# Splitting tile t+2 before the scattered stores, with the casts and first normalization in the first heads of a tile

## The chip, the cores and the metric

The kernel runs on one core of one Trainium2 chip. The metric is the device time of one execution in microseconds (us), here the median of repeated runs. The engines are named as in the profile: PE is TensorE, ACT is ScalarE, DVE is VectorE, POOL is GpSimd, and SP issues most of the DMAs.

## The reference, cut to what matters

```python
x = x + tanh(g_xattn) * gamma * attention(layernorm(x), ctx, ctx)     # 32 x 64 rows of 256
    # 8 heads of 8 channels; qk = q^T k * 8**-0.5, [256, 256] per head; softmax over keys; times v
h = layernorm(x)
logits = h @ router_weight.T + router_bias                            # 16 experts
top_val, top_idx = top_k(logits, 4);  w = softmax(top_val)
out = sum over the 4 experts of  w * ( ((up + 1) * gate * sigmoid(1.702 * gate)) @ down + down_bias )
    # gate, up = the two halves of h @ gate_up + bias, clipped at 7
x = x + tanh(g_ffn) * out
```

## The kernel before, in words

The 2048 rows are 16 tiles of 128 rows. A tile holds two batch items, so 16 pairs of item and head, called heads here and counted by `at` = 0 to 15 in the code. The program has three stages: attention and routing, a loop over 79 blocks of expert work, and the final sums.

The first stage is a software pipeline written out by hand. `steps` (line 218) calls each engine's `body` for t = -2 to 20, and a step of one engine works on several tiles at once: `s.on(lag)` and `s.tile(lag)` mean tile t - lag. In step t the engines do this:

- PE takes the scores of tile t (`score`, line 872) and, 27 heads later, the transposed scores (`score_T`, line 865) and the products with v (`value_product`, line 846). Both score banks have two buffers: PE waits at head g for DVE's maximum of head g - 2 and for ACT's exponential two heads earlier.
- DVE takes the maximum of every score bank (line 691) and between them, each at a fixed `at`, the two layer norms, the reciprocals of the softmax sums (line 741, heads 10 and 11) and the routing (lines 629 to 671). Its last routing result, `slots` (line 671, head 7), releases the scattered stores.
- ACT takes the exponentials (line 540) and in between casts and copies.
- The layer-normed tile t + 2 (`qf`) and the context tile (`kr`) are split into three bf16 parts each, so that products of bf16 parts carry float32 accuracy. ACT casts the first part (K1 line 549, Q1 line 552), POOL subtracts it (lines 484 and 490), ACT casts the second (K2 line 555, Q2 line 558), POOL subtracts again, which leaves the third (lines 494 and 496). DVE makes `qf` (line 734) from statistics (lines 710, 714, 723) and from POOL's reciprocal root (`rstd`, line 445). After line 496 `split_ready` lets SP load the parts into the stack that PE reads one step later (line 297, 12 DMAs a tile).
- POOL also makes, from DVE's 16 maxima of tile t - 1, two bf16 parts (`max_parts`, lines 454 and 455); PE transposes them at head 2 (line 927). It issues the four scattered stores of tile t - 5 (line 462, one for each chosen expert), and adds the attention result to x (lines 505 and 506).

Every engine takes its instructions in order. POOL's order in a step t is: `max_parts`, both `rstd`, store 0, line 484, store 1, line 490, line 494, line 496, stores 2 and 3, lines 505 and 506. From step 17 on (`tail`) the four stores are issued together; there is no splitting from step 14 on. The semaphores are the waits in the code: for example

```python
pool.wait_ge(S["k1_ready"], u + 1)     # before line 484: ACT's cast K1
pool.wait_ge(S["q2_ready"], u + 1)     # before line 496: ACT's cast Q2
pe.wait_ge(S["mpart_ready"], u + 1)    # before line 927, head 2
```

Of the kernel before, what the change touches and what calls it, by code (L numbers as in the profile page):

```python
# [22 lines left out]
ALU = mybir.AluOpType  # L23
# [9 lines left out]
TOPK = 4  # L33
# [6 lines left out]
def flamingo_gated_kernel(nc, x, ctx_in, g_xattn, g_ffn, gamma, router_w, router_b,  # L40
# [6 lines left out]
    NT = TOK // P  # L47
# [23 lines left out]
    with ExitStack() as stack:  # L71
# [17 lines left out]
        ctx = area[:, 0:1024].rearrange("p (s l) -> p s l", s=4)  # L89
# [314 lines left out]
        def _(pool):  # L404
# [52 lines left out]
            def scatter_rows(s, choices):  # L457

                u, uh, r = s.tile(5)
                pool.wait_ge(S["route2"], u + 1)  # L460
                for k in choices:
                    nc.gpsimd.indirect_dma_start(out=xd, out_offset=IndexOnAxis(slots[:, r, k:k + 1], 0),  # L462
                                                 in_=pay[:, r], in_offset=None).then_inc(sc_out[r], 16)

            def body(s):
                t = None if s.loop else 2 * s.half + s.odd

                tail = not s.loop and t > NT
# [4 lines left out]
                if s.on(-2):  # L473
                    u, uh, r = s.tile(-2)
                    rstd(rs1, u, r, S["var1"], S["rstd1"])
                if s.on(4):
                    u, uh, r = s.tile(4)
                    rstd(rs2, u, r, S["var2"], S["rstd2"])
                if s.on(5):
                    scatter_rows(s, range(TOPK) if tail else (0,))  # L480
                if s.on(-2):
                    u, uh, r = s.tile(-2)
                    pool.wait_ge(S["k1_ready"], u + 1)
                    nc.gpsimd.tensor_tensor(kr[:], ctx[:, u % 4], parts[:, r, K1], ALU.subtract).then_inc(S["kr_ready"], 1)
                if s.on(5) and not tail:
                    scatter_rows(s, (1,))
# [4 lines left out]
                if s.on(-2):  # L491
                    u, uh, r = s.tile(-2)
                    pool.wait_ge(S["k2_ready"], u + 1)
                    nc.gpsimd.tensor_tensor(parts[:, r, K3], kr[:], parts[:, r, K2], ALU.subtract)
                    pool.wait_ge(S["q2_ready"], u + 1)
                    nc.gpsimd.tensor_tensor(parts[:, r, Q3], qf[:], parts[:, r, Q2], ALU.subtract).then_inc(S["split_ready"], 1)
                if s.on(5) and not tail:
                    scatter_rows(s, (2, 3))
# [23 lines left out]
        def _(act_e):  # L522
            def body(s):
# [7 lines left out]
                if True:  # L531
                    for at in range(PAIRS):
# [8 lines left out]
                        if s.on(-2):  # L541

                            u, uh, r = s.tile(-2)
                            if at == 7:
                                act_e.wait_ge(ctx_in[u % 4], 16 * (u // 4 + 1))
                                if u >= 2:
                                    act_e.wait_ge(stk_in[(u - 2) % 4], 16 * 12 * ((u - 2) // 4 + 1))
                                wait(act_e, s, S["split_ready"], u)
                                nc.scalar.copy(parts[:, r, K1], ctx[:, u % 4]).then_inc(S["k1_ready"], 1)
                            if at == 10:  # L550
                                act_e.wait_ge(S["q_ready"], u + 1)
                                nc.scalar.copy(parts[:, r, Q1], qf[:]).then_inc(S["q1_ready"], 1)
                            if at == 11:
                                act_e.wait_ge(S["kr_ready"], u + 1)
                                nc.scalar.copy(parts[:, r, K2], kr[:]).then_inc(S["k2_ready"], 1)
                            if at == 13:
# [67 lines left out]
        def _(dve):  # L624
# [48 lines left out]
            def body(s):  # L673
# [9 lines left out]
                for at in range(PAIRS):  # L683
# [18 lines left out]
                    if s.on(-2) and at == 2:  # L702
# [8 lines left out]
                    if s.on(-2) and at == 3:  # L711
# [8 lines left out]
                    if s.on(-2) and at == 5:  # L720
# [9 lines left out]
                    if s.on(-2) and at == 9:  # L730
# [306 lines left out]
```

## Time and profile before

| | |
|---|---|
| runs | 638.93, 637.48, 653.54 us; median 638.93 |
| the profiled execution | 637.03 us, of which the span from first to last instruction is 635.2 |
| busy share of the span | PE 77%, DVE 76%, ACT 43%, POOL 38% |
| mean granted TensorE clock | 0.881 of full speed |
| first 45 us | start: first tiles, no transposed scores yet |
| 45 to 277 us | attention steps; 92.75 to 276.85 us with the scattered stores as well |
| 277 to 345 us | last step, tail and tables |
| 345 to 602 us | the expert blocks, PE busy 248 of 257 us |
| 602 to 635 us | the last sums |

Times in the rows are us from the start of the span unless marked ns. A group of matmuls of one line is one row. A bracket at the end of a row gives how long the engine was idle before it and what ended that. The granted clock (PEclk) is the mean of a stretch, in which the clock was at one of two levels, 2.4 GHz (1.00) or 1.2 GHz (0.50).

### The profile page before, as it was taken

To read this page: it belongs to the slowest core of one execution; us is meant where nothing else is said; L and a number is where in the kernel's file an instruction comes from. 1 tells how busy PE (TensorE), PEld (TensorE's weight loads), DVE (VectorE), ACT (ScalarE), POOL (GpSimd) and SP (SyncE) were. 2 spreads that over 40 slices of the span, in tenths; PEclk is the share of its full clock that TensorE was granted. 3 is DMA by queue.
4 is the path that set the end of the run, shared out by engine and by line. 5 is a ranking of instruction groups with operands and counts; after the bars stand their busy time and mean duration, and the time that the engine had idled before them with its cause. 6 is when DMAs were issued, how large, how long until landed. Compare 5 with 4: busy or idle time off the path is not lost.

```text
span 635.2 us, 13206 instructions
## 1 busy us (share of the span) xinstructions
PE 489.9 (77%) x3188; PEld 231.5 (36%) x3189; DVE 482.7 (76%) x1291; ACT 271.0 (43%) x626; POOL 241.6 (38%) x331
## 2 busy tenths in 40 slices
PE   0578778877877878788614899999999999999500
PEld 0122222222222222233202466666566656666300
DVE  4677878999887888796435578878878877887578
ACT  2137766566556665567500333333333333333200
POOL 8322334565446555436435033333333333333300
PEclk9999977899787786799955899999999999999855
DMA  2578555545555545456552222222322222231099
GB/s 78 145 219 256 180 161 158 166 142 155 161 165 156 156 145 163 112 173 194 168 206 82 68 87 85 81 78 80 88 82 78 83 79 86 85 93 59 2 337 324
DMA packets 84635, 86.05 MB, mean 135 GB/s; under 512 B 11353, under 2 KB 74864, under 8 KB 84592
## 3 DMA queue, kind: packets, MB, share of 16 engines
q1 hardware_dynamic: 76640, 67.95, 36.6%
q0 software_dynamic: 6864, 17.32, 7.7%
q8 instruction: 21, 0.34, 0.2%
q10 hardware_dynamic: 1088, 0.26, 0.2%
q14 instruction: 22, 0.18, 0.1%
HBM read 46.68 MB, written 27.93 MB: 117 GB/s over the span
## 4 chain that ended last, share of the span: by engine, by line
PE 54%; DVE 14%; DMA 8%; POOL 7%; issue 7%; SPq 7%; ACT 2%; DVEq 0%; POOLq 0%; ACTq 0%
PE bank L978 20%; PE bank L997 10%; PE bank L859 8%; PE bank L869 7%; DVE mx L691 5%; SPq L297 4%; DVE xs L832 3%; POOL xd L462 3%; DMA att_raw<-area 3%; PE bank L988 3%; PE bank L1007 3%; DMA area<-yd 1%; DMA work<-att_raw 1%; ACT work L540 1%; PE bank L946 1%
## 5 line engine op out<-in xcount | busy, mean ns | idle before, releaser
L691 DVE TENSOR_REDUCE mx<-bank 128x2 f32<-128x512 f32 x256 | 172.2, 680 | 45.2 <-PE bank L876 43.7
L540 ACT ACTIVATE work<-bank 128x512 f32<-128x512 f32 x256 | 150.0, 600 | 95.9 <-PE bank L869 91.7
L978 PE MATMUL bank<-wgu,work 128*128 x316 | 150.6, 599 | 2.3 <-ACT work L607 1.5
L515 POOL DMA_INDIRECT yd<-work,idxc x79 | 77.6, 983 | 179.3 <-DVE work L815 173.3
L869 PE MATMUL bank<-area 64*128 64x256 bf16 x512 | 110.3, 311 | 31.1 <-DVE mx L691 24.0
L876 PE MATMUL bank<-area 62*128 62x256 bf16 x512 | 117.0, 327 | 9.5 <-DMA area<-work 6.2
L859 PE MATMUL bank<-work 128*32 128x256 f32 x1024 | 98.2, 462 | 0.3
L997 PE MATMUL bank<-wdn,work 128*128 x316 | 81.7, 381 | 2.1 <-ACT work L619 2.1
L869 PEld LDWEIGHTS bank<-area 64*128 64x128 bf16 x512 | 33.6, 99 | 127.1 <-ACT work L540 91.2
L607 ACT COPY work<-bank 128x256 f32<-128x256 f32 x79 | 29.5, 373 | 101.9 <-PE bank L988 101.9
L805 DVE TENSOR_TENSOR work<-bank,area 128x512 f32<-128x512 f32 x79 | 54.6, 692 | 22.6 <-PE bank L978 19.5
L462 POOL DMA_INDIRECT xd<-pay,slots x64 | 64.4, 1007 | 19.0 <-issue 12.6
L978 PEld LDWEIGHTS bank<-wgu,work 128*128 128x128 f32 x316 | 54.1, 191 | 43.4 <-issue 41.6
L613 ACT ACTIVATE work<-work 128x256 f32<-128x256 f32 x79 | 34.7, 440 | 62.3 <-DVE work L807 62.3
L997 PEld LDWEIGHTS bank<-wdn,work 128*128 128x128 f32 x316 | 53.9, 190 | 7.4 <-issue 3.3
L445 POOL TENSOR_TENSOR rs<-rs,minus_half 128x1 f32<-128x1 f32 x32 | 17.8, 557 | 100.2 <-DVE rs L723 70.4
L741 DVE RECIPROCAL work<-work 128x128 f32<-128x128 f32 x32 | 29.7, 936 | 16.0 <-DMA work<-att_raw 16.0
L876 PEld LDWEIGHTS bank<-area 62*128 62x128 bf16 x512 | 32.9, 102 | 22.5 <-DVE mx L691 13.8
L988 PEld LDWEIGHTS bank<-ident,work 128*128 128x128 f32 x158 | 22.4, 142 | 43.3 <-issue 43.3
L821 DVE SCALAR_TENSOR_TENSOR work<-work 128x256 f32<-128x256 f32 x79 | 33.5, 425 | 2.7
L818 DVE TENSOR_TENSOR work<-work 128x256 f32<-128x256 f32 x79 | 33.5, 424 | 2.4 <-ACT work L613 1.5
L815 DVE TENSOR_TENSOR work<-bank,area 128x256 f32<-128x256 f32 x79 | 33.1, 418 | 2.4 <-PE bank L997 2.4
(135 smaller groups left out, 521.5 us busy)
## 6 DMA issues: line engine op xcount, KB each, us to landing
area<-work SPq DMA_DIRECT2D x192, 64.0 KB
work<-xd SPq DMA_DIRECT2D x79, 136.0 KB, 2.2
wgu<-in_L_ffn_gate_up_proj SPq DMA_DIRECT2D x16, 512.0 KB, 4.1
area<-yd SPq DMA_DIRECT2D x16, 512.0 KB, 8.3
wdn<-in_L_ffn_down_proj SPq DMA_DIRECT2D x16, 256.0 KB, 4.4
att_raw<-area SPq DMA_DIRECT2D x16, 256.0 KB, 2.7
work<-att_raw SPq DMA_DIRECT2D x64, 64.0 KB
area<-_L_ffn_gate_up_proj_bias SPq DMA_DIRECT2D x8, 512.0 KB, 6.6
```

The lines of the kernel that those rows point to most:

```text
L462: nc.gpsimd.indirect_dma_start(out=xd, out_offset=IndexOnAxis(slots[:, r, k:k + 1], 0), in_=pay[:, r], in_offset=None).then_inc(sc_out[r], 16)
L515: nc.gpsimd.indirect_dma_start(out=yd, out_offset=IndexOnAxis(idxc[:, slot:slot + 1], 0), in_=ysb[:, slot], in_offset=None, bounds_check=T ...
L540: nc.scalar.activation(prob[:, n % HEADS], ST[n % 2][:], ACT.Exp, scale=SCALE).then_inc(S["exp_ready"], 1)
L613: nc.scalar.activation(glu[:, slot % 2], gub[:, slot % 2, :, 0], ACT.Sigmoid, scale=ALPHA).then_inc(S["sig_ready"], 1)
L691: nc.vector.tensor_reduce(mx[:, t % 2, to:to + 2], S1[at % 2][:].rearrange("p (c l) -> p c l", c=2), AX.X, ALU.max).then_inc(S["max_ready" ...
L805: link(nc.vector.tensor_tensor(gub[:, slot % 2].rearrange("p f two -> p (f two)"), GU[slot % 2][:], bias_gu[:, e], ALU.add))
L859: ins = nc.tensor.matmul(PV[32 * strip:32 * (strip + 1), b * L:(b + 1) * L], vt_flat[:, u % 2, c, at:at + 4 * DH], prob[:, n % HEADS, c * ...
L869: return nc.tensor.matmul(ST[n % 2][:, c * L:(c + 1) * L], stk[lo:lo + 64, u % 4, 1, h, c * P:(c + 1) * P], stk[lo:lo + 64, u % 4, 0, h], ...
L876: return nc.tensor.matmul(S1[g % 2][:, c * L:(c + 1) * L], stk[lo:lo + MROW, u % 4, 0, h, c * P:(c + 1) * P], stk[lo:lo + MROW, u % 4, 1, ...
L978: ins = nc.tensor.matmul(GU[slot % 2][:], xT[:, slot % 2, c * P:(c + 1) * P], wgu[:, e, c], start=(c == 0), stop=(c == HC - 1))
L988: ins = nc.tensor.transpose(XTB[:, c * P:(c + 1) * P], xt[:, slot, c * P:(c + 1) * P], ident[:])
L997: ins = nc.tensor.matmul(YB[slot % 2][:, 0:H], actT[:, slot % 2, c * P:(c + 1) * P], wdn[:, e, c], start=(c == 0), stop=(c == HC - 1))
```

## The change: POOL's order in a step, and the place of the casts and the first layer norm

In POOL's step all four subtractions now stand ahead of the stores, and the four stores are issued together in every step. ACT's casts K1, K2, Q1, Q2 move from heads 7, 11, 10, 13 to heads 0, 2, 6, 8. DVE's statistics of tile t + 2 move from heads 2, 3, 5 to heads 1, 2, 3, and `qf` from head 9 to head 5. No instruction is added or removed.

```diff
             def body(s):
...
-                tail = not s.loop and t > NT
...
                 if s.on(-2):
                     u, uh, r = s.tile(-2)
+                    pool.wait_ge(S["k1_ready"], u + 1)
+                    nc.gpsimd.tensor_tensor(kr[:], ctx[:, u % 4], parts[:, r, K1], ALU.subtract).then_inc(S["kr_ready"], 1)
                     rstd(rs1, u, r, S["var1"], S["rstd1"])
+                    pool.wait_ge(S["k2_ready"], u + 1)
+                    nc.gpsimd.tensor_tensor(parts[:, r, K3], kr[:], parts[:, r, K2], ALU.subtract)
                 if s.on(4):
                     u, uh, r = s.tile(4)
                     rstd(rs2, u, r, S["var2"], S["rstd2"])
-                if s.on(5):
-                    scatter_rows(s, range(TOPK) if tail else (0,))
-                if s.on(-2):
-                    u, uh, r = s.tile(-2)
-                    pool.wait_ge(S["k1_ready"], u + 1)
-                    nc.gpsimd.tensor_tensor(kr[:], ctx[:, u % 4], parts[:, r, K1], ALU.subtract).then_inc(S["kr_ready"], 1)
-                if s.on(5) and not tail:
-                    scatter_rows(s, (1,))
                 if s.on(-2):
                     u, uh, r = s.tile(-2)
                     pool.wait_ge(S["q1_ready"], u + 1)
                     nc.gpsimd.tensor_tensor(qf[:], qf[:], parts[:, r, Q1], ALU.subtract).then_inc(S["rem_ready"], 1)
-                if s.on(-2):
-                    u, uh, r = s.tile(-2)
-                    pool.wait_ge(S["k2_ready"], u + 1)
-                    nc.gpsimd.tensor_tensor(parts[:, r, K3], kr[:], parts[:, r, K2], ALU.subtract)
                     pool.wait_ge(S["q2_ready"], u + 1)
                     nc.gpsimd.tensor_tensor(parts[:, r, Q3], qf[:], parts[:, r, Q2], ALU.subtract).then_inc(S["split_ready"], 1)
-                if s.on(5) and not tail:
-                    scatter_rows(s, (2, 3))
+                if s.on(5):
+                    scatter_rows(s)
...
-                            if at == 7:
+                            if at == 0:
...
                                 nc.scalar.copy(parts[:, r, K1], ctx[:, u % 4]).then_inc(S["k1_ready"], 1)
-                            if at == 10:
+                            if at == 2:
+                                act_e.wait_ge(S["kr_ready"], u + 1)
+                                nc.scalar.copy(parts[:, r, K2], kr[:]).then_inc(S["k2_ready"], 1)
+                            if at == 6:
                                 act_e.wait_ge(S["q_ready"], u + 1)
                                 nc.scalar.copy(parts[:, r, Q1], qf[:]).then_inc(S["q1_ready"], 1)
-                            if at == 11:
-                                act_e.wait_ge(S["kr_ready"], u + 1)
-                                nc.scalar.copy(parts[:, r, K2], kr[:]).then_inc(S["k2_ready"], 1)
-                            if at == 13:
+                            if at == 8:
                                 act_e.wait_ge(S["rem_ready"], u + 1)
                                 nc.scalar.copy(parts[:, r, Q2], qf[:]).then_inc(S["q2_ready"], 1)
...
-                    if s.on(-2) and at == 2:
+                    if s.on(-2) and at == 1:
...
                         nc.vector.bn_stats(st1[:], xs[:, u]).then_inc(S["stats1_link"], 1)
-                    if s.on(-2) and at == 3:
+                    if s.on(-2) and at == 2:
...
                         nc.vector.bn_aggr(mv1[:, r], st1[:]).then_inc(S["stats1"], 1)
...
-                    if s.on(-2) and at == 5:
+                    if s.on(-2) and at == 3:
...
                         nc.vector.tensor_scalar(rs1[:, r, 0:1], mv1[:, r, 1:2], EPS, None, ALU.add).then_inc(S["var1"], 1)
...
-                    if s.on(-2) and at == 9:
+                    if s.on(-2) and at == 5:
...
                         nc.vector.tensor_scalar(qf[:], xs[:, u], mv1[:, r, 0:1], rs1[:, r, 1:2],
                                                 ALU.subtract, ALU.mult).then_inc(S["q_ready"], 1)
```

On POOL, one steady step before reads as follows, from `max_parts` (lines 454, 455) to the addition to x (lines 505, 506); 484, 490, 494 and 496 are the four subtractions and 462 the scattered stores.

```order
L454 CAST mpart<-mx 128x2x16
L455 TENSOR_TENSOR mpart<-mx,mpart 128x2x16
L445 TENSOR_TENSOR rs<-rs,minus_half 128x1 x2
L462 DMA xd<-pay,slots 34944x272
L484 TENSOR_TENSOR area<-area,work 128x256
L462 DMA xd<-pay,slots 34944x272
L490 TENSOR_TENSOR area<-area,work 128x256
L494 TENSOR_TENSOR work<-area,work 128x256
L496 TENSOR_TENSOR work<-area,work 128x256
L462 DMA xd<-pay,slots 34944x272 x2
L505 TENSOR_TENSOR work<-work 128x256
L506 TENSOR_TENSOR xs<-xs,work 128x256
```

The same step on POOL after the change, where 475, 478, 485 and 487 are the subtractions for kr, K3, the rest of qf, and Q3, and 496 and 497 the addition to x:

```order
L454 CAST mpart<-mx 128x2x16
L455 TENSOR_TENSOR mpart<-mx,mpart 128x2x16
L475 TENSOR_TENSOR area<-area,work 128x256
L445 TENSOR_TENSOR rs<-rs,minus_half 128x1
L478 TENSOR_TENSOR work<-area,work 128x256
L445 TENSOR_TENSOR rs<-rs,minus_half 128x1
L485 TENSOR_TENSOR area<-area,work 128x256
L487 TENSOR_TENSOR work<-area,work 128x256
L462 DMA xd<-pay,slots 34944x272 x4
L496 TENSOR_TENSOR work<-work 128x256
L497 TENSOR_TENSOR xs<-xs,work 128x256
```

Two stores moved from ahead of the subtractions to behind them, and the first subtraction of kr moved ahead of both `rstd`.

On ACT, the part of a step before from the copy of mT (head 3) to the cast Q2 (head 13); 540 are the exponentials, 549, 552, 555, 558 the casts K1, Q1, K2, Q2.

```order
L575 COPY mT<-bank 64x128
L540 ACTIVATE work<-bank 128x512
L582 DMA area<-mT 2x16x128 x2
L540 ACTIVATE work<-bank 128x512 x3
L549 CAST work<-area 128x256
L540 ACTIVATE work<-bank 128x512 x3
L552 CAST work<-area 128x256
L540 ACTIVATE work<-bank 128x512
L555 CAST work<-area 128x256
L594 COPY hT<-bank 128x256
L540 ACTIVATE work<-bank 128x512 x2
L558 CAST work<-area 128x256
```

On ACT after, the step from the cast K1 at head 0 to the cast Q2 at head 8; 531 are the exponentials, 540, 543, 546, 549 the casts K1, K2, Q1, Q2, 557 the copy of v, 566 and 573 the copy and the DMAs of mT.

```order
L540 CAST work<-area 128x256
L531 ACTIVATE work<-bank 128x512 x2
L543 CAST work<-area 128x256
L557 ACTIVATE work<-bank,gates 128x32x8
L531 ACTIVATE work<-bank 128x512
L566 COPY mT<-bank 64x128
L531 ACTIVATE work<-bank 128x512
L573 DMA area<-mT 2x16x128 x2
L531 ACTIVATE work<-bank 128x512 x2
L546 CAST work<-area 128x256
L531 ACTIVATE work<-bank 128x512 x2
L549 CAST work<-area 128x256
```

Five exponentials fewer stand ahead of Q2, and K1 and K2 now stand ahead of the copies of v and mT.

## Rows read from the trace of the kernel before

**Rows 1.** Busy time by stretch, cut at successive starts of line 455.

```profile
core 0: us, PE busy (x) PEld busy (x) DVE busy (x) ACT busy (x) POOL busy (x), PEclk, DMA share, GB/s
...
114.28:260.85 146.57, 113.62 (x1120) 38.91 (x1116) 125.24 (x323) 92.02 (x194) 77.71 (x113) 0.82 0.51 154
149.77:167.08 17.31, 13.09 (x139) 4.69 (x139) 15.67 (x41) 11.40 (x25) 9.67 (x14) 0.90 0.56 163
185.78:205.37 19.59, 15.19 (x139) 5.09 (x139) 15.35 (x40) 11.47 (x24) 9.79 (x14) 0.74 0.48 145
223.34:240.85 17.51, 14.22 (x139) 4.76 (x135) 15.76 (x40) 11.29 (x24) 9.63 (x15) 0.79 0.51 159
260.85:276.85 16.00, 13.53 (x121) 4.51 (x121) 11.97 (x28) 8.43 (x17) 6.42 (x9) 0.68 0.46 137
276.85:291.27 14.42, 12.05 (x142) 4.41 (x139) 13.89 (x39) 10.17 (x21) 6.44 (x10) 1.00 0.65 201
```

**Rows 2.** Timeline of POOL through one step: start, us, line, operation [idle before].

```profile
185.78 0.24 POOL L455 TENSOR_TENSOR mpart<-mx,mpart 128x32 bf16<-128x32 f32 x1
...
192.89 1.07 POOL L462 DMA_INDIRECT xd<-pay,slots  x1 [0.52 <-DVE slots L671]
...
200.47 0.67 POOL L496 TENSOR_TENSOR work<-area,work 128x256 bf16<-128x256 f32 x1 [2.09 <-ACT work L558]
201.29 0.99 POOL L462 DMA_INDIRECT xd<-pay,slots  x1 [0.15 <-issue]
202.58 0.96 POOL L462 DMA_INDIRECT xd<-pay,slots  x1 [0.30 <-issue]
...
204.41 0.73 POOL L506 TENSOR_TENSOR xs<-xs,work 128x256 f32<-128x256 f32 x1
...
205.37 0.24 POOL L455 TENSOR_TENSOR mpart<-mx,mpart 128x32 bf16<-128x32 f32 x1
```

**Rows 3.** Timeline of PE, the transpose at head 2 of the same step.

```profile
186.08 0.24 PE L927 MATMUL bank<-identb,mpart 128*64 128x128 bf16 x1 [1.84 <-POOL mpart L455]
```

**Rows 4.** Waits between 149.77 and 167.08 us: total, times, longest.

```profile
DVE mx L691 <- PE bank L876: 1.6, 3, 0.9
...
PE bank L927 <- POOL mpart L455: 1.2, 1, 1.2
```

**Rows 5.** Waits between 223.34 and 240.85 us.

```profile
PEld bank L927 <- POOL mpart L455: 0.4, 1, 0.4
```

**Rows 6.** Timeline of ACT: the exponential of head 8, and the cast Q2.

```profile
192.45 0.60 ACT L540 ACTIVATE work<-bank 128x512 f32<-128x512 f32 x1
...
199.99 0.40 ACT L558 CAST work<-area 128x256 bf16<-128x256 f32 x1
```

**Rows 7.** Timeline of POOL: first and last of four stores issued together.

```profile
267.89 1.07 POOL L462 DMA_INDIRECT xd<-pay,slots  x1 [0.50 <-DVE slots L671]
...
271.81 0.96 POOL L462 DMA_INDIRECT xd<-pay,slots  x1 [0.30 <-issue]
```

**Rows 8.** Line 734 (qf) on DVE: shortest, median and longest, ns.

```profile
L734 DVE TENSOR_SCALAR area<-xs,mv,rs x16: 398/408/806, 5.5 to 250.3; 128x256 f32<-128x256 f32 x16
```

**Rows 9.** Timeline of the first 12 us, lines of the first split.

```profile
3.41 0.40 ACT L549 CAST work<-area 128x256 bf16<-128x256 f32 x1 [1.34 <-DMA area<-in_ctx]
...
4.86 0.57 POOL L445 TENSOR_TENSOR rs<-rs,minus_half 128x1 f32<-128x1 f32 x1
...
7.03 3.47 DVE L676 MEMSET area<- 128x4096 uint32 x1 [0.80 <-issue]
...
10.52 1.92 SPq L297 DMA_DIRECT2D area<-work  x3
```

**Rows 10.** Timeline of SP's issues: first and last of a step, and the next first.

```profile
181.91 0.37 SPq L313 DMA_DIRECT2D att_raw<-area  x1
...
194.08 0.47 SPq L348 DMA_DIRECT2D wdn<-in_L_ffn_down_proj  x1
201.49 0.37 SPq L313 DMA_DIRECT2D att_raw<-area  x1
```

More of the change, by code:

```diff
@@ L455, in max_parts, with scatter_rows @@
                 nc.gpsimd.tensor_tensor(mpart[:, :, 1], mine, mpart[:, :, 0], ALU.subtract).then_inc(S["mpart_ready"], 1)
-            def scatter_rows(s, choices):
+            def scatter_rows(s):
                 u, uh, r = s.tile(5)
                 pool.wait_ge(S["route2"], u + 1)
-                for k in choices:
+                for k in range(TOPK):
                     nc.gpsimd.indirect_dma_start(out=xd, out_offset=IndexOnAxis(slots[:, r, k:k + 1], 0),
```

## The prediction

> **What bounds the kernel now.** I read the busy time by stretch first, then POOL's timeline over one step, then the waits of PE in single steps. The stretches are cut at successive starts of line 455, the last thing that POOL makes for PE in a step. Eight steps with all the work in them run from 114.28 to 260.85 us, 146.57 / 8 = 18.32 us each, while DVE, the busiest engine that isn't pipelined, is busy 125.24 / 8 = 15.65 us of each [rows 1]. So 2.7 us of a step belong to no engine. The next stretch but one, which has no splitting in it, takes 14.42 us with DVE busy 13.89 [rows 1]: there the pipeline runs nearly at DVE's pace.
>
> POOL's timeline shows a closed loop. `max_parts` ends at 186.02, PE transposes it at 186.08 and had been idle 1.84 us for it [rows 2, 3]. After that transpose PE, ACT and DVE go through heads 3 to 13; only then comes Q2, at 199.99 [rows 6]; POOL has waited 2.09 us for it, subtracts, issues stores 2 and 3, adds to x, and makes the next `max_parts` at 205.37 [rows 2]. Round this loop it is 205.37 - 185.78 = 19.59 us, and that is the step. POOL is idle half of it (busy 9.79 us [rows 1]) but stands at the wrong place: it waits for a cast at head 13 with 5 us of its own work still to do before head 2 of the next step.
>
> The second cost rides on it. In the step of 19.59 us the granted clock is 0.74 of full, in the step of 17.31 it is 0.90, and in the stretch of 14.42 us without such a wait it is 1.00 [rows 1].
>
> **The change part by part.** Nothing is removed or added; instructions move.
>
> POOL's loop. Q2 moves from behind head 13 to behind head 8, whose exponential ends at 192.45 + 0.60 = 193.05: 199.99 - 193.05 = 6.94 us earlier [rows 6]. Against that all four stores now stand behind the last subtraction. Four in a row take 271.81 + 0.96 - 267.89 = 4.88 us [rows 7], the two there now take 202.58 + 0.96 - 201.29 = 2.25 [rows 2], so 2.63 more. The loop becomes 19.59 - 6.94 + 2.63 = 15.28 us. That is below DVE's 15.35 to 15.76 busy us in single steps [rows 1], so POOL stops setting the step, though with almost no slack: what is late next is DVE, then POOL again.
>
> What a step then takes. The floor is DVE's work, 15.35 us [rows 1]. The upper end is that nothing is gained, 18.32. I take the value from the nearest row, the step of 17.31 us: it has PE waiting 1.2 us at the transpose and nothing else of POOL's [rows 4]. Without that wait it is 16.1. That leaves DVE about half a us idle, much as in the stretch of 14.42. Eight steps: 8 x (18.32 - 16.1) = 17.8 us.
>
> The step after the eight has no splitting, but begins behind a late POOL and takes 16.00 at a clock of 0.68; its successor, with the same work, takes 14.42 at 1.00 [rows 1]. I count 1.6 us. The step ahead of the eight, where the stores begin, I count as nothing, at most 2.2 like the others.
>
> The moved DVE work (statistics one head earlier, qf at head 5) is the same work, and DVE isn't idle for it, as long as `rstd` comes in time: POOL makes it after kr, two heads ahead of qf, and there has nothing else to do. Its cost lies between nothing and one `rstd`, 0.57 us [rows 9], a step; I take nothing, since POOL was waiting 4 heads' time at that place before. Line 734 itself varies from 398 to 806 ns [rows 8], long where it runs beside a POOL operation on kr, and at its new place it may fall beside K3 or beside nothing: between 0.4 us gained and 0.4 lost a step; I take nothing.
>
> The Trainium skill's page "SBUF — State Buffer", section "Who interferes with whom", says that DVE in a mode that uses both ports, which a tensor_scalar can enter, and GpSimd exclude each other for a whole instruction. The two lengths of line 734 agree with that. By it the payload's tensor_scalar at head 8, which will now meet the subtractions on POOL, could take the same 0.4 us more a step, 3 us in the whole; the sum would be 622.
>
> ACT's casts K1 and K2, 0.40 us each [rows 9], move to heads 0 and 2. ACT is busy 11.4 of a step of 17.31 us [rows 1], and the two score buffers let it lag; cover gone, it is 0.8 us a step.
>
> The queue of SP. The loads of the next stack wait for `split_ready`, which now comes earlier, but they stand behind the write of the attention sums, issued at head 14; SP issues one step's DMAs from 181.91 to 194.55, 12.6 us, and then waits until 201.49 [rows 10]. At 16.1 us a step there remain 3.5 us of slack, so transfers neither gain nor bound.
>
> The start. For the first tile K1 is ready at 3.81, POOL begins `rstd` at 4.86 [rows 9], and now kr, 0.67 us like its sister [rows 2], stands ahead of it. The qf, the fill of the stack by DVE at 7.03 and SP's first loads at 10.52 [rows 9] follow in a chain, and SP then issues without a gap: 0.6 us later.
>
> Sum: 17.8 + 1.6 - 0.6 = 18.8 us. The profiled execution took 637.03, so 618.2. The median of the runs shown is 1.9 above that execution; I add about half and forecast 619.
>
> **The rivals.**
>
> A: the clock, not the wait. The step from 223.34 to 240.85 us takes 17.51 though its wait at the transpose is only 0.4 us; its clock is 0.79 [rows 1, 5]. So the clock falls without POOL's long wait too, and the two reciprocals at heads 10 and 11, which don't move, may be what makes PE idle. Then steps stay near (17.31 + 17.51) / 2 = 17.4: 8 x 0.92 + 1.6 - 0.6 = 8.4 us, 629 to 630. Against it: the stretch of 14.42 has the same reciprocals and runs at 1.00. The Trainium skill's page "TensorE: Matmul & The Clock Gate", section "A second HAM failure mode: psum-queue depth-cycling", describes this: short idle gaps between groups of matmuls are enough to make the clock go back and forth. The 0.79 agrees with it, the 1.00 doesn't.
>
> B: the loop still binds. With 15.28 us against DVE's 15.35 it takes little: Q2 now needs the subtraction behind `rstd` of the second norm, which waits for DVE at head 6, then Q1. If Q2 really comes two heads later, 2 us at this pace, the loop is 17.3 and the time again 629. The 2.09 us that POOL waits before line 496 now [rows 2] show how such waits add up; for two heads late nothing else speaks.
>
> C: slower. K2 at head 2 makes ACT wait for kr, which stands behind `max_parts` and K1 on POOL; behind it on ACT are the copy of v, the exponential of head 3 and the copy of mT, and PE waits for them. It decides if `max_parts` still ends later than some 2.7 us into a step, when ACT has done head 2's exponential. Then PE stops at every step's start and runs on at the low clock, and every step is like the one of 19.59 us [rows 1]: 8 x (19.59 - 18.32) + 0.6 = 10.8 us more, 648 to 649. Against it: by the loop above `max_parts` comes about 2 us earlier relative to the step.
>
> That the change doesn't do what it says can be left out, since the order on the engines is fixed in the program.
>
> **How the numbers follow.** The forecast with its near variants has 0.68: from 608 (all steps at DVE's 15.35, 23.8 + 1.6 + 2.2 us) to 627 (16.9 us a step). A has 0.16, B 0.07, C 0.09. The range of 8 in 10 reaches from 608 into A and B: 608 to 631. About 2% is what a measurement of this kernel can tell from no change, here 12.8 us: below 626.2 faster, above 651.7 slower. Nearly all of the forecast lies below 626.2 and a little of A: 0.68. A, B, and half of C are within: 0.27. For slower there remain 0.05.
>
> **What would show it.** In the changed kernel the idle time of PE before line 927 should be under 0.5 us in the steady steps, POOL's four stores should start about 10 us into the step and `max_parts` should follow the addition to x at most 2 us into the next. Steps should be 15.4 to 16.9 us with DVE busy over 15.3 of them and the clock above 0.85. The first SP load should start at about 11.1 us. From 345 us on, shifted, nothing should change: the expert stage takes 257 us now. Steps of over 17.2 us with no wait before line 927 would mean A, POOL's wait before Q3 of over 1 us with a wait before line 927 B, ACT idle before K2 C.

## The result and the profile after

The changed kernel takes 605.13 us, median of 4 runs (601.1 to 614.16), beside 641.94 us for the kernel before in the same series (637.48 to 653.54). The ratio is 0.9455, with an interval of 0.9415 to 0.9495: 5.5% faster. Some runs are slower at a lower granted clock (here 614.16 us at 0.905, beside 0.937 to 0.94 in the others); the ratio leaves these out, so it is not that of the two medians. The forecast was 619 us, the range 608 to 631. The sign is right; the gain is much larger than forecast, and the time lies under the range. The profiled execution of the changed kernel takes 604.93 us, against 637.03 before: 32.1 us less, where the sum had 18.8.

The page of the changed kernel: the span, busy time of each engine, and the granted clock in 40 slices.

```profile
span 603.1 us, 13206 instructions
...
PE 465.9 (77%) x3188; PEld 226.6 (38%) x3189; DVE 478.3 (79%) x1291; ACT 270.2 (45%) x626; POOL 240.8 (40%) x331
...
PEclk9999997997999999999559999999999999999855
```

Before the expert stage, the digits are 9 nearly everywhere; the two 7 hold the step ahead of the eight and one of the eight (141.29 to 157.44 us: 16.15 us at a clock of 0.79); the two 5 belong to the stretch between the attention and the experts, where PE has little to do, and the last 8 and 5s to the end of the program. The mean clock is 0.937 against 0.881.

Busy time by stretch, cut at successive starts of line 455 as in [rows 1]: the step ahead of the eight, the eight steps, one of them, the step after them, its successor. First one stretch of the kernel before that stands in no row yet, the step ahead of its eight; then the changed kernel.

```profile
92.75:114.28 21.53, 18.64 (x161) 5.78 (x153) 17.17 (x46) 12.18 (x26) 9.89 (x15) 0.66 0.61 190
```

```profile
core 0: us, PE busy (x) PEld busy (x) DVE busy (x) ACT busy (x) POOL busy (x), PEclk, DMA share, GB/s
94.10:111.71 17.61, 14.85 (x163) 5.09 (x157) 16.15 (x46) 12.49 (x27) 9.72 (x14) 0.92 0.64 193
111.71:233.50 121.79, 98.45 (x1112) 35.83 (x1112) 119.57 (x320) 90.07 (x191) 76.44 (x113) 0.97 0.61 186
203.41:218.45 15.04, 12.03 (x143) 4.45 (x139) 15.04 (x41) 11.27 (x24) 9.54 (x15) 1.00 0.63 189
233.50:246.75 13.25, 10.85 (x129) 3.98 (x125) 13.19 (x33) 9.27 (x19) 6.45 (x10) 1.00 0.62 189
246.75:261.16 14.41, 12.04 (x142) 4.44 (x139) 13.88 (x39) 10.17 (x21) 6.45 (x9) 1.00 0.63 192
```

This table accounts for the whole difference. The first cut comes 94.10 - 92.75 = 1.35 us later; the step ahead is 21.53 - 17.61 = 3.92 shorter; the eight steps 146.57 - 121.79 = 24.78; the step after 16.00 - 13.25 = 2.75; its successor the same (14.42, 14.41); and from there to the end of the span 343.93 - 341.94 = 1.99. Together 32.1. A step takes 15.22 us on average in place of 18.32, and DVE is now busy 119.57 of 121.79 us. The row of 14.41 is the control: its work did not change, its clock was 1.00 before and is 1.00 now, and its time is the same.

POOL's timeline through one step, which answers to [rows 2].

```profile
203.41 0.24 POOL L455 TENSOR_TENSOR mpart<-mx,mpart 128x32 bf16<-128x32 f32 x1
203.61 0.67 POOL L475 TENSOR_TENSOR area<-area,work 128x256 f32<-128x256 f32 x1
206.10 0.57 POOL L445 TENSOR_TENSOR rs<-rs,minus_half 128x1 f32<-128x1 f32 x1 [1.82 <-DVE rs L714]
...
209.21 0.55 POOL L445 TENSOR_TENSOR rs<-rs,minus_half 128x1 f32<-128x1 f32 x1 [1.90 <-DVE rs L710]
...
210.92 0.67 POOL L487 TENSOR_TENSOR work<-area,work 128x256 bf16<-128x256 f32 x1 [0.52 <-ACT work L549]
211.75 1.07 POOL L462 DMA_INDIRECT xd<-pay,slots  x1 [0.17 <-issue]
...
215.68 0.96 POOL L462 DMA_INDIRECT xd<-pay,slots  x1 [0.31 <-issue]
216.66 0.74 POOL L496 TENSOR_TENSOR work<-work 128x256 f32<-128x256 f32 x1
217.49 0.73 POOL L497 TENSOR_TENSOR xs<-xs,work 128x256 f32<-128x256 f32 x1
...
218.45 0.24 POOL L455 TENSOR_TENSOR mpart<-mx,mpart 128x32 bf16<-128x32 f32 x1
```

The wait for Q2 (line 549 in the changed kernel) was 2.09 us and is 0.52. The four stores stand in one row, 215.68 + 0.96 - 211.75 = 4.89 us, and the two operations of line 496 and 497 and `max_parts` follow at once. The waits of the same step (total, times, longest) say what PE sees of it; line 918 is what line 927 was in [rows 3, 4].

```profile
POOL work L487 <- ACT work L549: 0.5, 1, 0.5
...
PEld bank L918 <- POOL mpart L455: 0.2, 1, 0.2
```

1.84 us of waiting before the transpose have become 0.2. At the start of the program, the first `rstd` and SP's first load of the stack, which answer to [rows 9]:

```profile
5.42 0.57 POOL L445 TENSOR_TENSOR rs<-rs,minus_half 128x1 f32<-128x1 f32 x1
...
11.09 1.92 SPq L297 DMA_DIRECT2D area<-work  x3
```

Both come later by the one subtraction that now stands ahead: 5.42 - 4.86 = 0.56 us and 11.09 - 10.52 = 0.57. SP's issues at the end of a step, which answer to [rows 10]:

```profile
215.15 0.56 SPq L348 DMA_DIRECT2D wdn<-in_L_ffn_down_proj  x1
216.62 0.37 SPq L313 DMA_DIRECT2D att_raw<-area  x1
```

Of nearly 7 us of slack 216.62 - 215.71 = 0.9 are left; the forecast had 3.5 at 16.1 us a step. SP hardly waits now, and its queue is close to binding: in another execution of the changed kernel (the last of the experiments) PE waits once 0.94 us for a load of the stack, and the next step takes 15.36 us. The first product of the expert stage (line 978 before, 969 after: minimum, median and longest ns, first and last start):

```profile
L978 PE MATMUL bank<-wgu,work x316: 589/592/1061, 350.3 to 592.8; 128*128 x158
```

```profile
L969 PE MATMUL bank<-wgu,work x316: 589/592/692, 319.5 to 560.3; 128*128 x158
```

From first to last it is 242.5 us before and 240.8 after, with the same median. These 1.7 us are most of the 1.99 behind the attention, and nothing in the change speaks for them: in the other execution of the changed kernel the same stretch takes 244.9 us. So a stage that the change doesn't touch varies by some 4 us from one execution to the next, and small differences between kernels are better read from the steps than from the whole time.

### The profile page after: what moved, and what is told of

It reads as the page before. It is cut to its first block, busy times and chain, and to the rows that moved or that the text cites. A ratio compares the mean times of both kernels' runs of the same rounds, so it can differ in the third digit from the quotient of the medians.

```text
span 603.1 us, 13206 instructions
## 1 busy us (share of the span) xinstructions
PE 465.9 (77%) x3188; PEld 226.6 (38%) x3189; DVE 478.3 (79%) x1291; ACT 270.2 (45%) x626; POOL 240.8 (40%) x331
## 4 chain that ended last, share of the span: by engine, by line
PE 48%; DVE 30%; DMA 7%; SPq 5%; issue 5%; ACT 2%; POOL 2%; DVEq 0%; ACTq 0%; POOLq 0%
PE bank L969 21%; DVE mx L682 14%; PE bank L988 10%; PE bank L850 5%; PE bank L860 5%; DVE work L732 4%; DVE xs L823 4%; SPq L297 3%; PE bank L979 3%; PE bank L998 3%; DMA yd<-work,idxc 1%; DMA area<-yd 1%; DMA work<-att_raw 1%; DMA att_raw<-area 1%; ACT work L531 1%
## 5 line engine op out<-in xcount | busy, mean ns | idle before, releaser
L682 DVE TENSOR_REDUCE mx<-bank 128x2 f32<-128x512 f32 x256 | 170.2, 677 | 18.0 <-PE bank L867 16.8
L969 PE MATMUL bank<-wgu,work 128*128 x316 | 149.1, 594 | 2.3 <-ACT work L598 1.5
L860 PE MATMUL bank<-area 64*128 64x256 bf16 x512 | 101.8, 283 | 33.1 <-DVE mx L682 26.6
L867 PE MATMUL bank<-area 62*128 62x256 bf16 x512 | 108.9, 300 | 11.6 <-DMA area<-work 6.3
L850 PE MATMUL bank<-work 128*32 128x256 f32 x1024 | 86.0, 410 | 0.3
L860 PEld LDWEIGHTS bank<-area 64*128 64x128 bf16 x512 | 30.9, 95 | 119.6 <-ACT work L531 79.9
L867 PEld LDWEIGHTS bank<-area 62*128 62x128 bf16 x512 | 29.6, 97 | 23.2 <-DVE mx L682 15.7
```

Source lines behind the costliest of these rows:

```text
L682: nc.vector.tensor_reduce(mx[:, t % 2, to:to + 2], S1[at % 2][:].rearrange("p (c l) -> p c l", c=2), AX.X, ALU.max).then_inc(S["max_ready" ...
L850: ins = nc.tensor.matmul(PV[32 * strip:32 * (strip + 1), b * L:(b + 1) * L], vt_flat[:, u % 2, c, at:at + 4 * DH], prob[:, n % HEADS, c * ...
L860: return nc.tensor.matmul(ST[n % 2][:, c * L:(c + 1) * L], stk[lo:lo + 64, u % 4, 1, h, c * P:(c + 1) * P], stk[lo:lo + 64, u % 4, 0, h], ...
L867: return nc.tensor.matmul(S1[g % 2][:, c * L:(c + 1) * L], stk[lo:lo + MROW, u % 4, 0, h, c * P:(c + 1) * P], stk[lo:lo + MROW, u % 4, 1, ...
L969: ins = nc.tensor.matmul(GU[slot % 2][:], xT[:, slot % 2, c * P:(c + 1) * P], wgu[:, e, c], start=(c == 0), stop=(c == HC - 1))
```

## The experiments

What was open: whether both halves of the change are needed; how much of a step's 3.1 us is the wait of PE and how much the clock; and what sets the step of 15.04 us that is left.

**The two halves.** The first kernel moves only the stores behind the last subtraction; casts and first normalization stay in the late heads. The second moves casts and normalization, with POOL's subtractions in their order, and leaves the stores spread, one, one and two.

```diff
@@ first kernel, from before @@
-                if s.on(5):
-                    scatter_rows(s, range(TOPK) if tail else (0,))
...
-                if s.on(5) and not tail:
-                    scatter_rows(s, (1,))
...
-                if s.on(5) and not tail:
-                    scatter_rows(s, (2, 3))
+                if s.on(5):
+                    scatter_rows(s, range(TOPK))
@@ second kernel, from before @@
-                            if at == 7:
+                            if at == 0:
...
-                            if at == 13:
+                            if at == 8:
...
-                    if s.on(-2) and at == 9:
+                    if s.on(-2) and at == 5:
```

> Only the four stores move (behind the last subtraction); casts, statistics and qf stay in their late heads, and POOL makes rstd first. Theory 1, the loop: what set the step was the round from max_parts over PE's heads 3 to 13, Q2, the last subtraction, the stores and the addition to x back to max_parts; two more stores in it add 2.63 us, a step goes from 18.3 to about 20.9 us and ten such steps give 660 to 666 us. Rival, the stores: stores between the subtractions were what held the split up, and putting them together is what paid; then the time is 605 to 620 us.

> Casts, statistics and qf early as after the change, but store 0 ahead of the third subtraction, store 1 ahead of the last, stores 2 and 3 behind it, as before. Theory 1, the loop: store 0 waits for the slots of head 7, so Q2 comes 1.5 to 2 us later than after the change, ACT stands still for it at head 8, and two stores fewer behind it give the 2.63 us back: 16 to 17 us a step, 612 to 625 us. Rival, the early casts are all: 603 to 607 us, as after the change.

The stores alone: 661.49 us (652.86 to 671.74), 1.0231 of before [1.0149, 1.0313]: slower, though whether by 2% isn't settled. One step of it by stretch, and its waits, from the profiled execution of 666.67 us:

```profile
115.33:135.92 20.59, 13.65 (x139) 4.90 (x139) 14.74 (x40) 11.28 (x24) 9.63 (x15) 0.83 0.45 137
```

```profile
PE bank L922 <- POOL mpart L455: 4.6, 1, 4.6
```

The step is 20.59 us where the loop with 2.63 us of stores more had given 20.9: the price of the stores in POOL's loop is as computed, and PE waits 4.6 us for it. All eight steps take 20.3 to 20.7 us, at clocks from 0.67 to 0.88: here the loop alone sets the step, whatever the clock. The casts alone: 635.86 us (626.28 to 639.09), 0.9855 [0.9741, 0.9969], over the 612 to 625 expected. Its cast Q2 on ACT, and two steps by stretch:

```profile
178.80 0.40 ACT L555 CAST work<-area 128x256 bf16<-128x256 f32 x1 [1.87 <-POOL area L487]
```

```profile
149.64:169.26 19.62, 17.59 (x147) 5.27 (x139) 15.18 (x41) 11.37 (x25) 9.71 (x14) 0.62 0.47 144
169.26:186.64 17.38, 13.28 (x143) 4.66 (x139) 14.85 (x41) 11.15 (x25) 9.71 (x14) 0.90 0.55 163
```

With store 0, which waits for the slots of head 7, ahead of the third subtraction (line 487 in this kernel), ACT stands 1.87 us before Q2 and the exponentials behind it come late. The wait of PE has moved from head 2 to head 8; the clock is low again (0.79 over the eight steps), and the steps are 17.4 to 19.6 us. So neither half gives the gain: the first loses, the second brings 1.4% (0.3 to 2.6). The early casts need POOL to answer at once, and the stores behind the last subtraction are what lets it.

**Wait or clock.** Matmuls whose result is overwritten fill PE's wait at head 2 and the reciprocals' heads, once in the kernel before, once in the changed one; nothing else is different.

```diff
+            def filler(copied, count):
+                pe.wait_ge(S["m_T_copied"], copied)
+                for _ in range(count):
+                    nc.tensor.matmul(MVB[:, 256:512], ones[:], ones[:].unsqueeze(1).to_broadcast([P, 2, P]), start=True, stop=True)
...
+                        if t >= 5:
+                            filler(u, 8)
                         pe.wait_ge(S["mpart_ready"], u + 1)
...
+                    if at in (11, 12, 13) and 5 <= t < NT:
+                        filler(t, 4)
```

> The kernel before, with filler matmuls of 256 columns on PE in a bank that nobody reads then: 8 ahead of the wait at head 2 and 4 at each of heads 11, 12 and 13, in the steps with stores. Theory 1 with the clock as a second cost: the filler keeps the granted clock near 1.00, the wait for max_parts stays at 1 us or more, steps go from 18.3 to 16.5 to 17 us, 618 to 626 us. Rival, the clock alone: steps of about 15 us and 605 to 610 us, as after the change. If the clock doesn't rise, 637 to 645 us and nothing is told apart.

> The changed kernel with the same filler. Theory: its steps run at DVE's pace (15.04 us) apart from the one that fell to the low clock (17.32 us); the filler hides beside DVE and lifts that step: 599 to 604 us, ratio to the changed kernel 0.99 to 1.00. Rival, PE sets the pace too: 8 x 0.107 + 12 x 0.107 = 2.1 us a step more, 620 us or more.

Before with filler: 633.77 us, 0.9892 [0.983, 0.9954], over the 618 to 626 expected. Changed with filler: 622.74, 0.9733 [0.968, 0.9787], not the 599 to 604 expected but in the range of the rival, by which PE would set the pace too (2.1 us a step more). A step of each by stretch, before with filler first, and there the filler and the transpose on PE:

```profile
132.85:149.99 17.14, 14.14 (x159) 6.07 (x159) 15.68 (x41) 11.38 (x24) 9.66 (x14) 1.00 0.54 167
```

```profile
131.78 1.05 PE L875 MATMUL bank<-ones 128*128 128x256 bf16 x8
133.15 0.24 PE L934 MATMUL bank<-identb,mpart 128*64 128x128 bf16 x1 [0.33 <-POOL mpart L455]
```

```profile
143.84:160.01 16.17, 13.99 (x163) 6.03 (x159) 14.83 (x41) 11.48 (x26) 9.56 (x15) 1.00 0.63 193
```

Both run at the full clock. The old order then takes 17.2 us a step and no less: at full speed its loop still binds. The new order with the same filler takes 16.17, which is 1.13 more than without: filler is not free where PE has no wait to hide it in. (Its profiled span is 23.2 us longer than the changed kernel's. The steps have 12.2 of that; 11.8 lie behind them, 7.3 in the expert stage, which has no filler and varies by itself.) So of the 3.1 us a step that the change brought, the wait and loop at full clock are worth between 17.2 - 16.17 = 1.0 (filler costs both the same) and 17.2 - 15.04 = 2.1 (it costs the old order nothing), and the clock that the wait pulled down the rest, 1.0 to 2.1. Which end is nearer stays open. The kernel before has steps of 17.19 and 17.31 us at a clock of 0.90 without filler, as long as these at 1.00: either filler costs the old order something as well, or that much of the clock is worth nothing there.

**What sets 15.04 us.** POOL was given more ahead of `max_parts`, one `pow` on one column or three (0.56 us each); in another kernel DVE was given an operation more at head 12.

```diff
+                    if t >= 5:
+                        for n in range(3):
+                            nc.gpsimd.tensor_tensor(scratch[:, n:n + 1], ident[:, 0:1], zpay[:, 0:1], ALU.pow)
                     max_parts(s.tile(1)[0])
...
+                    if at == 12 and 5 <= 2 * s.half + s.odd < NT:
+                        nc.vector.bn_stats(st3[:], iota_f[:].rearrange("p n k e -> p (n k e)"))
```

> The changed kernel with one more POOL operation of 0.56 us (a power on one column, as in rstd) ahead of max_parts in the steps from 5 on. In the changed kernel PE waits 0.3 us for max_parts in a steady step, so the loop and DVE are about level. Theory 1, the loop still stands right behind DVE: a step grows by 0.3 to 0.56 us, 15.04 to 15.5, 4 to 7 us in all if the clock stays high, 609 to 613 us. Rival, slack of half a us or more: no change, 603 to 607 us.

> The same with three such operations, 1.67 us. Theory 1 with the clock as a second cost: the wait for max_parts comes back with about 1.5 us, a step grows by 1.5 us from it and by 1 to 2 us more because the granted clock falls again behind the wait: 17.5 to 18.5 us a step, 630 to 640 us. If only the wait counts and the clock stays: 16.6 us a step, 620 to 622 us.

> The changed kernel with one more DVE operation in each of the steps 5 to 15, statistics over 192 columns at head 12, about 0.35 us. Theory: a step of 15.04 us is now DVE's work, so it grows by 0.3 to 0.35 us, 3 to 4 us in all: 607 to 610 us, about 1.005 of the changed kernel. Rival, PE or POOL's loop sets the step: no change, 603 to 606 us.

One `pow`: 609.6 us (600.24 to 610.84, too wide apart to tell 609 from 603); two of its steps at the full clock stay at 15.04 (line 455 starts at 122.35, 137.39 and 152.43), so the loop has about half a us of slack there. The eight steps take 15.52 on average, though, 0.30 more than without, at a mean clock of 0.93; PE waits 0.25 to 0.5 us before the transpose in six of them. Three: 618.15, 0.9641 [0.9556, 0.9725], under both times expected (620 to 622 and 630 to 640); PE waits 1.4 us before the transpose again. Two steps in succession, and the eight together:

```profile
128.65:145.40 16.75, 13.15 (x153) 4.73 (x152) 16.72 (x45) 12.48 (x27) 11.14 (x18) 1.00 0.63 189
145.40:163.19 17.79, 15.00 (x117) 5.12 (x121) 12.68 (x33) 9.51 (x20) 11.11 (x19) 0.55 0.45 136
```

```profile
112.11:249.14 137.03, 110.74 (x1112) 38.66 (x1112) 120.44 (x318) 91.10 (x192) 88.93 (x136) 0.84 0.54 163
```

At 1.00 the step is 1.71 longer than 15.04, about the 1.67 us put in (the other step at 1.00, the last of the eight, takes 16.21); then the clock falls to 0.55, nearly its lower level (1.2 of 2.4 GHz). Each step has the same work; the counts differ since the cuts are POOL's. Over the eight steps the mean clock is 0.84, against 0.97 without the three operations, 0.93 with one, and 0.82 in the kernel before. Nothing was added but operations on POOL, and all that PE sees of them is the wait, which is the plainest evidence that the clock hung on it. A step takes 137.03 / 8 = 17.13 us, 1.91 more than 15.22; how much of that is the clock doesn't come out of it.

More work on DVE: 605.92, 0.9494 [0.9419, 0.9568], and the steps are 15.03 us, not longer. My theory that DVE's work sets the step falls. The rows of DVE at head 0 say why, first the changed kernel, then the one with more work on DVE:

```profile
216.93 0.67 DVE L682 TENSOR_REDUCE mx<-bank 128x2 f32<-128x512 f32 x1
217.52 0.72 DVE L634 COPY top<-best 128x8 f32<-128x8 f32 x1
```

```profile
167.78 0.53 DVE L635 COPY top<-best 128x8 f32<-128x8 f32 x1
```

A copy of eight columns takes 0.72 us and ends at 218.24, just as POOL's addition of line 497 (217.49 + 0.73 = 218.22). With more work on DVE the copy starts 0.22 us behind POOL's addition (167.78 - 167.56) instead of 0.03, is shorter by 0.19 and ends at the same place of the step. So most of its time isn't work but waiting for POOL, and counts as busy. The Trainium skill's page "SBUF — State Buffer", section "Who interferes with whom", says that a copy can enter a mode of DVE that shares a port pair with GpSimd, and that whoever is second is blocked for a whole instruction, while tensor_reduce never is. The copy of 0.72 us and the maxima of 0.67 beside POOL agree.

So a loop runs through both engines: POOL's addition, DVE's copy, DVE's heads up to the variance of line 710, the second `rstd` (POOL waits 1.90 us for it), the subtraction of line 485, Q2, the last subtraction, the stores, the addition. From the end of one copy to the next, 203.20 to 218.24 us, it takes 15.04. The 1.82 us for line 714 don't count, since POOL waits again behind them. The changed kernel has one step that shows the price: it begins behind a copy that came ahead of POOL's addition, at 110.61 us, and took 0.16, and it takes 14.54.

```profile
111.71:126.25 14.54, 11.83 (x139) 4.32 (x139) 14.47 (x40) 11.23 (x24) 9.54 (x15) 1.00 0.61 180
```

Two ways out of the loop were tried: qf on POOL, so that DVE, with 0.38 us less to do, comes to the copy before POOL's addition starts (POOL still waits for both variances); and no copy, the eight best written in place.

```diff
                     rstd(rs1, u, r, S["var1"], S["rstd1"])
+                    if t > 1:
+                        pool.wait_ge(S["rstd1"], u + 1)
+                        wait(pool, s, S["split_ready"], u)
+                        nc.gpsimd.tensor_scalar(qf[:], xs[:, u], mv1[:, r, 0:1], rs1[:, r, 1:2],
+                                                ALU.subtract, ALU.mult).then_inc(S["q_ready"], 1)
...
-                        nc.vector.max(best[:], lg[:]).then_inc(S["route_link"], 1)
+                        nc.vector.max(top[:, u], lg[:]).then_inc(S["route_link"], 1)
...
-                        nc.vector.tensor_copy(top[:, bass.ds(u, 1)], best[:].unsqueeze(1))
```

Of the kernels below, the first has qf on POOL throughout, and up to step 1 the casts at their old heads and `rstd` first, to undo the later start. The others leave the start as changed: the second has no copy, the third is the diff's first edit (DVE makes qf up to step 1, POOL from step 2 on), the fourth both edits, the fifth the changed kernel itself once more.

> A try to go further: qf is made by POOL right behind rstd, where POOL stands idle before the second rstd, and not by DVE; in steps 0 and 1, where K1 at head 0 waits 9.7 us for the context tile and holds ACT and POOL up, casts stay at their old heads and rstd stands first. Theory: DVE sets the step and loses 0.2 to 0.35 us of it, 14.7 to 14.85 us a step, and the start gets 1 us back: 600 to 603 us. Rival, POOL's loop sets the step: qf on POOL makes Q2 later and the step longer, 607 to 612 us.

> The changed kernel without the copy of the eight best values into top at head 0: the maximum writes them there. In the changed kernel's steps of 15.04 us that copy takes 0.72 us in place of 0.17 and ends just as POOL's addition to x ends, and one more DVE operation didn't lengthen the step. Theory 2, a second loop by the copy: DVE stands still at head 0 until POOL's addition to x is over, that addition waits for the stores, Q3, Q2 and so for DVE's heads 1 to 8; without the copy head 0 takes 0.8 us again and steps fall to 14.7 us, 2 to 3 us less in all, 600 to 603 us. Rival, something else ends at head 0 (loads of the stack, PE): steps stay at 15.04 us, 604 to 606 us.

> The changed kernel with qf on POOL from step 2 on, the start untouched. The earlier try had steps of 14.54 us but a start longer by 3 us. Theory 2: steps of 14.54 us, start as in the changed kernel, 598 to 602 us. Rival: qf on POOL itself lengthened the start, or the time is bound elsewhere: 604 to 607 us.

> Both: no copy, and qf on POOL from step 2 on. Theory 2: DVE's own work sets the step, 14.4 to 14.55 us, 597 to 601 us. Rival, as for the two single ones: 604 to 607 us.

> The changed kernel once more, on the same chip as the three others: 601 to 606 us, 0.94 to 0.95 of the kernel before, steady steps of 15.04 us where the clock is at 1.00.

With qf on POOL throughout: 606.29, 0.9455 [0.9386, 0.9523]. A step by stretch, and the copy:

```profile
142.08:156.62 14.54, 11.95 (x143) 4.40 (x139) 14.37 (x40) 11.16 (x24) 10.87 (x15) 1.00 0.64 190
```

```profile
155.63 0.16 DVE L645 COPY top<-best 128x8 f32<-128x8 f32 x1
```

The step is 0.50 shorter and the copy takes 0.16, 0.56 less than 0.72: it starts at 155.63, just before POOL's addition at 155.64. But the `max_parts` with which the step ahead of the eight begins comes at 97.22 us, against 94.10, so the old heads in the first steps don't mend the start, and the gain is spent there. Without the copy (609.02, 0.9507 [0.9446, 0.9569]) the steps stay at 15.00, not the shorter ones expected. DVE and POOL there:

```profile
201.16 0.69 DVE L637 TENSOR_TENSOR hot<-iota_f,tidx 128x64 f32<-128x64 f32 x1
```

```profile
199.93 0.73 POOL L497 TENSOR_TENSOR xs<-xs,work 128x256 f32<-128x256 f32 x1
...
201.10 0.67 POOL L475 TENSOR_TENSOR area<-area,work 128x256 f32<-128x256 f32 x1
```

The wait went on to the next operation of DVE with two inputs in SBUF, which takes 0.20 us in the changed kernel (at 219.23 us) and 0.69 here, beside POOL's next subtraction. Taking away one blocked instruction isn't enough while the loop stands.

qf on POOL from step 2 on: 603.98 us, 0.9414 [0.9349, 0.9479]. Both edits: 602.75 (598.7 to 608.83), 0.943 [0.9368, 0.9493], with seven of the eight steps at 14.4 to 14.6. Among the eight steps of either, PE waits once for a load of the stack (1.80 and 1.33 us), and the next step takes 17.68 and 15.59. The changed kernel beside them on the same chip: 607.28, 0.9486 [0.9427, 0.9544]. The medians are 3.3 and 4.5 us lower, as 0.5 us in each of some eight steps would give, but the intervals overlap: that they beat the changed kernel is likely, not settled.

## Why the prediction was right in sign and short in size

**The bound and the loop.** Right. POOL's loop was the bound: 2.63 us more in it alone made the step 20.59, and with Q2 early the wait before the transpose is 0.2 us, under the 0.5 named. The first of the four stores starts at 211.75, 9.9 us behind 201.89, where the step's first maximum starts (216.93 less a step of 15.04); `max_parts` ends 218.69 - 216.93 = 1.8 us into the next, as forecast. The loop itself was computed as 15.28; the steady step is 15.04.

**The step of 16.1 us.** This is the step of the prediction that failed: "I take the value from the nearest row, the step of 17.31 us: it has PE waiting 1.2 us at the transpose and nothing else of POOL's [rows 4]. Without that wait it is 16.1." Measured: 15.04 at a clock of 1.00 and 15.22 on average, eight steps 24.8 instead of 17.8. The 1.2 us that PE showed at the transpose were not all that the loop cost that step: 17.31 - 15.04 = 2.27 went. The row had a granted clock of 0.90 [rows 1], and the low clock was a second consequence of the same wait, not a property of the work; the prediction said "The second cost rides on it" and then took the clock as given. How the missing 1.07 us divide is open. If filler costs the old order nothing, its 17.2 us at a clock of 1.00 say that the clock of 0.90 cost this row next to nothing and the loop 2.1 rather than 1.2; if it costs the 1.13 us that it costs the new one, the loop cost 1.0 and the clock the rest. The sums for the near variants don't give their ends either: 637.03 less 23.8 + 1.6 + 2.2 is 609.4, not 608, and 16.9 us a step give 624.7, not 627.

**The steps before and after.** The same error, in two terms. "I count 1.6 us" for the step after the eight came from 16.00 - 14.42; it now takes 13.25, less than its successor, since `max_parts` no longer starts it late: 2.75. The step ahead "I count as nothing, at most 2.2": 3.9. Its clock was 0.66 and is 0.92. Together with the eight steps these are 7.0 + 1.15 + 3.9 = 12.05 of the 13.3 us between 618.2 and 604.93; 0.75 goes the other way at the start, and 1.99 came behind the attention, where nothing was forecast.

**The start.** SP's first load came 0.57 us later for the 0.6 forecast. At the start of line 455 the first `max_parts` is 32.67 - 32.22 = 0.45 late, the second 48.07 - 45.12 = 2.95, the fifth, with which the step ahead of the eight begins, 1.35. The 2.95 show on ACT in step 1. K1 waits there for a block of context that lands at the same time in both kernels (K1 starts at 36.93 before and at 36.87 now), but K1 now stands at head 0, and the copy of v, ahead of it before, behind it. The copy of v before; K1 and the copy of v now:

```profile
33.18 0.47 ACT L566 ACTIVATE work<-bank,gates 128x256 f32<-128x256 f32 x1 [3.68 <-PE bank L919]
```

```profile
36.87 0.40 ACT L540 CAST work<-area 128x256 bf16<-128x256 f32 x1 [9.68 <-DMA area<-in_ctx]
...
38.36 0.47 ACT L557 ACTIVATE work<-bank,gates 128x256 f32<-128x256 f32 x1
```

The copy of v comes 5.2 us later and that step's first exponential 44.01 - 41.05 = 3.0. The prediction weighed the 0.40 us of the casts, not a wait of K1 for its load. Why 1.6 of the 2.95 are made good by the fifth `max_parts` stays open. In the kernel with the old heads up to step 1 the second comes at 47.01, 1.06 earlier, but the three steps that follow lose 4.2 us against the changed kernel's, the last of them at a clock of 0.76.

**DVE as the floor.** "POOL stops setting the step ... what is late next is DVE, then POOL again" is half right. DVE has no idle time left (15.04 of 15.04), but part of that is the copy's wait for POOL; work added to DVE doesn't lengthen the step, and with qf off DVE and the copy free it is 14.54. What sets 14.54 wasn't tried. Nor was 15.35 a floor: in the row that gave it DVE's line 647 takes 0.52 us (at 203.23), against 0.20 for the same operation in the changed kernel, so the busy time was longer than the work before, too. The contention that I weighed for line 734 and the payload came in another place: in the steady steps qf takes 0.38 us and the payload's tensor_scalar 0.40, both free, so the 622 us fell, and it is the copy at head 0 that waits, for 0.56 us. That is the rule of the Trainium skill's page "SBUF — State Buffer", section "Who interferes with whom", at an instruction that I hadn't looked at.

**The rivals.** A, the clock falls anyway: fell. The reciprocals stand where they stood, and the step at 203.41 has a clock of 1.00. One step of the eight did run low with no wait of POOL's (0.79, and the same step in the other execution, at 140.98 us); why wasn't found. The Trainium skill's page "TensorE: Matmul & The Clock Gate", section "A second HAM failure mode: psum-queue depth-cycling", which would have short gaps suffice, isn't borne out in the steady steps, which keep 1.00 with gaps of up to 0.67 us on PE. B, the loop still binds at 17.3: fell, with 0.52 us before line 487 instead of the over 1 us named. The link that it named, the second norm's `rstd` ahead of the third subtraction, is the one that the loop of 15.04 us goes through. C, ACT held up by K2: fell in the steady steps. Its mechanism exists, though: it is what the early casts with spread stores ran into, at Q2 instead of K2, and what K1 did in step 1.

## What to carry to other kernels

When a wait is taken away, don't price the rest from a row that has a smaller wait of the same kind: what one engine shows of a loop need not be all that the loop costs, and the granted clock of the row may be a part of the cost. Take the floor from a stretch without the wait, at the full clock. Where several engines hand one tile round, draw the loop with all its links and look where the longest piece of work stands in it; moving the producers early and the long issue late were each worth little or less than nothing, and 5.5% together. An engine that shows as fully busy need not be the bound: look for an operation that is longer than its own kind elsewhere, and for what ends with it on another engine.

## What the runs showed that I had not expected

Three `pow`s of 0.56 us ahead of `max_parts`, and with them a wait of 1.4 us, took the mean clock of the eight steps from 0.97 to 0.84; a step of 17.79 us at 0.55 followed one of 16.75 at 1.00. Twenty filler matmuls a step held the clock at 1.00 in the old order and gained about 1 us a step; in the new order they cost 1.13. And an instruction of 0.16 us on DVE can take 0.72 because an addition of 0.73 runs on POOL; without it, the next one with two inputs takes the wait (0.69 for 0.20), and the step stays as it was.
